# Graph layers of a four-block network: more edge gathers ahead of the sums, VectorE work by fours, no dummy matmuls

### What is the reference?

```python
h = (x @ W.T).reshape(n, heads, out_ch)
e = leaky_relu(alpha_src[src] + alpha_dst[dst], 0.2)
e = jnp.exp(e - m[dst])                       # m: segment_max of e (block 3: one maximum)
alpha = e / (segment_sum(e, dst) + eps)
out = segment_sum(alpha[:, :, None] * h[src], dst)
```

### Which lines change?

The gather ring is made of units of four tiles that may lie in several rooms. In the attention layers the columns of x and of normed x (`G.xT`, `G.xn`) serve as rooms: they are copied to DRAM in a table stage (`park`) and copied back in a summing stage (`back`), once the tiles that lay in them are summed. The slots filled ahead of the sums are then 32, 96, 76, 116 and 92 in attention layers 0 to 4. The 25 scatters move from the weight stage to the table stage, and four loads from GpSimd's queue to ScalarE's. VectorE makes one-hots and scales rows for four tiles in one instruction; the edge weights are copied behind the rows in the slot, so that one matmul does both products. In layer 0 VectorE scales two heads, not one, and three banks are used, not two. The matmuls of constants are gone.

```diff
-HOT, TB = 12, 4
+HB, TB = 3, 4
...
-                for t in range(T):
-                    pool.indirect_dma_start(fill[:, :], bass.IndirectOffsetOnAxis(ap=G.first_at[:, t:t + 1], axis=0),
-                                            AL[:, t, H:2 * H], None).then_inc(dmoved, 16)
-                pool.wait_ge(dmoved, 16 * T)
...
-                for g in range(CT):
-                    at = g * TT * 128
-                    pool.dma_start(dT[:, g, :, :], fill[at:at + TT * 128, :].rearrange("(t q) h -> t q h", t=TT)).then_inc(dload, 16)
-                if sums:
-                    for g in range(sums.slots):
-                        sums.gather(pool, g)
+                for g in range(sums.slots):
+                    sums.gather(pool, g)
...
+                for g in range(CT):
+                    at = g * TT * 128
+                    act.dma_start(L[:, g, :, :], fill[at:at + TT * 128, :].rearrange("(t q) h -> t q h", t=TT)).then_inc(dload, 16)
...
-    def __init__(self, G, s, table, W, H, TW, acc, slots, room=None):
-        self.G, self.table, self.W, self.H, self.TW, self.acc, self.slots = G, table, W, H, TW, acc, slots
+    def __init__(self, G, s, table, W, H, TW, acc, slots, rooms=(), lent=()):
+        self.G, self.table, self.W, self.H, self.TW, self.acc = G, table, W, H, TW, acc
         self.HT = TW.shape[2] if H else 0
         self.WH = W + self.HT
         self.wide = self.WH > 512
-        self.banks = 2 if self.wide else 5
+        self.banks = 3 if self.wide else 5
         self.C = W // H if H else W
-        self.split = 0 if H == 1 else 1 if self.wide else H // 2
-        width = self.WH if self.wide else W
-        if room is None:
-            self.R = s.sb("R", [128, slots, width])
-        else:
-            self.R = room[:, 0:slots * width].rearrange("p (u w) -> p u w", u=slots)
-        self.hot = [s.sb(f"hot{j}", [128, P]) for j in range(HOT)]
-        self.got = [s.sem(f"got{j}") for j in range(slots)]
+        self.split = 0 if H <= 1 else H // 2
+        four = TB * self.WH
+        self.units = [room[:, i * four:(i + 1) * four].rearrange("p (u w) -> p u w", u=TB)
+                      for room in list(lent) + list(rooms) for i in range(room.shape[1] // four)]
+        self.lent = TB * sum(room.shape[1] // four for room in lent)
+        for i in range(slots // TB):
+            self.units.append(s.sb(f"R{i}", [128, TB, self.WH]))
+        self.slots = TB * len(self.units)
+        self.hot = [s.sb(f"hot{j}", [128, TB, P]) for j in range(HB)]
...
+    def at(self, g):
+        ring = self.slots - self.lent
+        return (g, 0) if g < self.slots else (self.lent + (g - self.slots) % ring, 1 + (g - self.slots) // ring)
+
+    def row(self, g):
+        u = self.at(g)[0]
+        return self.units[u // TB][:, u % TB, :]
+
+    def free(self, eng, g):
+        if g >= self.slots:
+            eng.wait_ge(self.summed, g - (self.slots - self.lent) + 1)
...
-        if self.wide and g % TB == 0:
-            if g >= self.slots:
-                act.wait_ge(self.summed, g + TB - self.slots)
-            act.activation(self.R[:, u:u + TB, W:self.WH], self.TW[:, g:g + TB, :], ACT.Copy).then_inc(self.tails, 1)
...
+    def one_hots(self, v, b):
+        if b >= HB:
+            v.wait_ge(self.summed, (b - HB + 1) * TB)
+        v.tensor_tensor(self.hot[b % HB][:, :, :], self.G.iota[:, :].unsqueeze(1).to_broadcast([128, TB, P]),
+                        self.G.edges[:, b * TB:(b + 1) * TB, 2:3].bitcast(F32).to_broadcast([128, TB, P]),
                         ALU.is_equal).then_inc(self.hot_done, 1)
 
-    def scale(self, v, g):
-        if self.split:
-            self.landed(v, g)
-            r = self.R[:, g % self.slots, 0:self.split * self.C].rearrange("p (h c) -> p h c", h=self.split)
-            v.tensor_tensor(r, r, self.TW[:, g, 0:self.split].unsqueeze(2).to_broadcast([128, self.split, self.C]), ALU.mult).then_inc(self.low, 1)
+    def scale(self, v, b):
+        if not self.H:
+            return
+        g, n = b * TB, self.split
+        four = self.units[self.at(g)[0] // TB]
+        self.free(v, g + TB - 1)
+        v.tensor_copy(four[:, :, self.W:self.WH], self.TW[:, g:g + TB, :]).then_inc(self.tails, 1)
+        if n:
+            for j in range(TB):
+                self.landed(v, g + j)
+            r = four[:, :, 0:n * self.C].rearrange("p t (h c) -> p t h c", h=n)
+            v.tensor_tensor(r, r, self.TW[:, g:g + TB, 0:n].unsqueeze(3).to_broadcast([128, TB, n, self.C]), ALU.mult).then_inc(self.low, 1)
...
         if self.wide:
             for a in range(2):
-                mm = pe.matmul(self.G.PS[0:P, 2 * k + a, 0:half], self.hot[g % HOT][:, :], self.R[:, u, a * half:(a + 1) * half],
-                               start=True, stop=True)
+                mm = pe.matmul(self.G.PS[0:P, 2 * k + a, 0:half], hot, r[:, a * half:(a + 1) * half], start=True, stop=True)
         else:
-            if self.H:
-                pe.matmul(self.G.PS[0:P, k, self.W:self.WH], self.hot[g % HOT][:, :], self.TW[:, g, :], start=True, stop=True)
-            mm = pe.matmul(self.G.PS[0:P, k, 0:self.W], self.hot[g % HOT][:, :], self.R[:, u, :], start=True, stop=True)
+            mm = pe.matmul(self.G.PS[0:P, k, 0:self.WH], hot, r, start=True, stop=True)
...
-        if not self.wide:
-            keep_clock(pe, self.G)
...
+                if back:
+                    sp.wait_ge(sums.summed, sums.lent)
+                    for to, of in back:
+                        sp.dma_start(to, of).then_inc(restored, 16)
+                    sp.wait_ge(restored, 16 * len(back))
...
-                for g in range(3):
-                    sums.one_hot(v, g)
-                for g in range(ET):
-                    if g + 3 < ET:
-                        sums.one_hot(v, g + 3)
-                    sums.scale(v, g)
-                    if g:
-                        sums.add(v, g - 1)
-                    if ranking and g % 15 == 14 and g >= 30 and (g - 30) // 15 < T:
-                        ranking.step(v, (g - 30) // 15)
-                sums.add(v, ET - 1)
+                sums.one_hots(v, 0)
+                sums.one_hots(v, 1)
+                sums.scale(v, 0)
+                for b in range(NB):
+                    if b + 2 < NB:
+                        sums.one_hots(v, b + 2)
+                    if b + 1 < NB:
+                        sums.scale(v, b + 1)
+                    for g in range(b * TB, (b + 1) * TB):
+                        sums.add(v, g)
...
-                for _ in range(0 if sums.wide else 16):
-                    keep_clock(pe, G)
...
+                for to, of in park:
+                    sp.dma_start(to, of).then_inc(parked, 16)
                 store(sp, 0)
+                if park:
+                    sp.wait_ge(parked, 16 * len(park))
...
+                    if H:
+                        fill = G.fills[H]
+                        for t in range(T):
+                            pool.wait_ge(scores, t + 1)
+                            pool.indirect_dma_start(fill[:, :], bass.IndirectOffsetOnAxis(ap=G.first_at[:, t:t + 1], axis=0),
+                                                    AL[:, t, H:2 * H], None).then_inc(moved, 16)
+                        pool.wait_ge(moved, 16 * T)
...
-        gat(nc, G, 0, G.xn, KD, p("W1_T"), 512, 4, p("b1"), acc, 24, eps=1e-16)
+        xT, xn = flat3(G.xT), flat3(G.xn)
+        gat(nc, G, 0, G.xn, KD, p("W1_T"), 512, 4, p("b1"), acc, 8, eps=1e-16, rooms=(xT, xn), park=((G.kept[0], xT), (G.kept[1], xn)))
...
-        gat(nc, G, 1, h, 4, p("W2_T"), D, 1, p("b2"), acc2, 48, eps=1e-16, room=flat3(h), spare=acc[:, :, 260:388])
+        gat(nc, G, 1, h, 4, p("W2_T"), D, 1, p("b2"), acc2, 0, eps=1e-16, rooms=(flat3(h),), lent=(xT, xn),
+            back=((xT, G.kept[0]), (xn, G.kept[1])))
...
-            gat(nc, G, 2, G.xn, KD, p("W1"), D, 4, p("b1"), acc, 24, loops=True, room=room)
+            gat(nc, G, 2, G.xn, KD, p("W1"), D, 4, p("b1"), acc, 12, loops=True, rooms=(room, xn, xT),
+                park=((G.kept[0], xT), (G.kept[1], xn)))
...
-        gat(nc, G, 3, h, KD, p("W2"), D, 1, p("b2"), acc, 40, loops=True)
+        gat(nc, G, 3, h, KD, p("W2"), D, 1, p("b2"), acc, 44, loops=True, rooms=(room,), lent=(xT, xn),
+            back=((xT, G.kept[0]), (xn, G.kept[1])))
...
-            gat(nc, G, 4, G.xn, KD, p("gat_w_T"), D, 4, p("gat_b"), acc, 28, eps=1e-16, everywhere=True, room=room)
+            gat(nc, G, 4, G.xn, KD, p("gat_w_T"), D, 4, p("gat_b"), acc, 16, eps=1e-16, everywhere=True, rooms=(room,), lent=(xT, xn),
+                park=((G.kept[0], xT), (G.kept[1], xn)), back=((xT, G.kept[0]), (xn, G.kept[1])))
```

More of the change, by code:

```diff
@@ L2169, in _, with edge_weights @@
                 pool.wait_ge(moved, 16 * CT)
-def edge_weights(nc, G, AL, H, TW, loops, everywhere, sums, spare=None):
+def edge_weights(nc, G, AL, H, TW, loops, everywhere, sums):
     TH, RR, NQ = T * H, 4, ET // 4
@@ L2191, in edge_weights @@
         S1 = s.sb("S1", [128, ET, H])
```

(127 more changed lines are left out.)

### What did one profiled run look like?

One profiled execution on the slowest core, in us unless ns is written; L12 is line 12 of the kernel. 1 busy time (PEld: TensorE's weight loads), 2 busy tenths in 40 slices (PEclk: granted clock), 3 DMA queues, 4 the chain that ended last, 5 costly groups with the idle time before them and its releaser, 6 DMA issues. The chain is left out here.

```text
span 11029.6 us, 111181 instructions
## 1 busy us (share of the span) xinstructions
PE 7314.3 (66%) x31462; PEld 4706.5 (43%) x31462; DVE 5229.6 (47%) x12836; ACT 2746.5 (25%) x6151; POOL 3562.4 (32%) x3597
## 2 busy tenths in 40 slices
PE   5465666599567648758956763884837737856856
PEld 4452333344434435537734442562423325533434
DVE  6452246522667634541046563445549846552231
ACT  0011100022366313212224321321222214322211
POOL 2523256300256346420043644651110044630021
PEclk5557877799789867779977885776869968878968
DMA  3110033200256333214423323320000022320012
GB/s 93 36 32 12 14 92 88 55 35 18 87 161 175 87 98 89 64 31 159 152 79 89 88 63 111 90 74 2 14 26 0 10 84 86 88 56 9 7 50 81
DMA packets 439940, 740.63 MB, mean 67 GB/s; under 512 B 172477, under 2 KB 268699, under 8 KB 437425
## 3 DMA queue, kind: packets, MB, share of 16 engines
q0 software_dynamic: 182080, 437.26, 14.3%
q1 hardware_dynamic: 239123, 276.05, 8.0%
q10 hardware_dynamic: 18136, 20.19, 0.5%
HBM read 659.96 MB, written 72.93 MB: 66 GB/s over the span
## 5 line engine op out<-in xcount | busy, mean ns | idle before, releaser
L2490 DVE TENSOR_TENSOR acc<-acc,PS 125x256 f32 (+4 forms) x2080 | 883.7, 425 | 1496.0 <-PE PS L2512 925.8
L2448 POOL DMA_INDIRECT R<-table,edges x1248 | 1193.8, 957 | 940.3 <-PE PS L2512 304.7
L2511 PEld LDWEIGHTS PS<-TW,hot 128*125 128x125 f32 x3328 | 693.6, 231 | 977.5 <-issue 653.4
L2448 POOL DMA_INDIRECT room<-table,edges x832 | 803.3, 966 | 721.5 <-PE PS L2512 496.8
L2520 PE MATMUL PS<-iota_b,ident_b 128*128 128x500 bf16 x2160 | 966.1, 454 | 6.6 <-PEq L71 6.6
L2511 PE MATMUL PS<-TW,hot 128*125 128x1 f32 (+3 forms) x3328 | 592.8, 249 | 413.9 <-DVE room L2477 148.6
L2512 PE MATMUL PS<-R,hot 128*125 128x256 f32 x1664 | 707.9, 515 | 219.6 <-DVE hot L2470 131.3
L2268 PE MATMUL PS<-S,hotT 125*128 125x100 bf16 (+1 forms) x6240 | 370.8, 221 | 605.7 <-DVE hotT L2375 444.2
L2464 ACT ACTIVATE R<-R,TW 128x128 f32<-128x128 f32 (+1 forms) x1664 | 608.3, 419 | 505.8 <-DMA R<-table,edges 449.8
L2470 DVE TENSOR_TENSOR hot<-iota,edges 128x125 f32<-128x125 f32 x2496 | 706.8, 284 | 31.4 <-PEq L71 30.5
L2512 PE MATMUL PS<-room,hot 128*125 128x256 f32 x1664 | 671.5, 490 | 0.0
(11 more groups left out here) (705 smaller groups left out, 13290.8 us busy)
## 6 DMA issues: line engine op xcount, KB each, us to landing
rowb<-slo_row SPq DMA_DIRECT2D x260, 250.0 KB
W<-in_L_ffn_W1p SPq DMA_DIRECT2D x32, 1024.0 KB
W<-in_L_ffn_W2p SPq DMA_DIRECT2D x32, 1024.0 KB
near<-dst_row SPq DMA_DIRECT2D x98, 256.0 KB
R<-table,edges POOLq DMA_INDIRECT x1248
W<-in_L_ffn_w SPq DMA_DIRECT2D x16, 1024.0 KB
room<-table,edges POOLq DMA_INDIRECT x832
hib<-hi_mask SPq DMA_DIRECT2D x260, 50.0 KB
```

The source lines that it names most:

```text
L2448: pool.indirect_dma_start(self.R[:, u, 0:self.W], None, self.table[:, :], bass.IndirectOffsetOnAxis(ap=self.G.edges[:, g, 0:1], axis=0)).t ...
L2490: v.tensor_tensor(to, to, self.G.PS[0:P, k, 0:self.WH], ALU.add).then_inc(self.put, 1)
L2511: pe.matmul(self.G.PS[0:P, k, self.W:self.WH], self.hot[g % HOT][:, :], self.TW[:, g, :], start=True, stop=True)
```

### How long did it take before?

| what | value |
| --- | --- |
| time, median of 3 runs | 11050.73 us (11020.43 to 11052.33) |
| the profiled execution's own time | 11031.31 us |
| its span | 11029.6 us |
| TensorE busy | 7314.3 us (66%) |
| VectorE busy | 5229.6 us (47%) |
| ScalarE busy | 2746.5 us (25%) |
| GpSimd busy | 3562.4 us (32%) |
| granted TensorE clock, mean | 0.782 |

### What happened to the run time?

New time over old: 1.021, so slower.

The changed kernel takes 11271.95 us (median of 8 runs, 11264.86 to 11284.79), the kernel before 11043.33 us beside it: ratio 1.021, interval 1.0199 to 1.0221, so 2.1% or some 229 us slower. The forecast was 10940 us.

What follows compares the result with a forecast made beforehand. The prediction took GpSimd's gather floor, 1.26 us a tile, to bound the sums once consumers sped up. Sums -485, early gathers +315 and parking +60 gave -110 us: 10940 us, between 10710 and 11140, with chance 0.68 for faster.

Steps and rivals of the forecast that it cites:

- the ring full at the end: Summing stages: the gather ring is full at the end, read as consumers losing time in small stalls; no time given.
- Gathers ahead: Weight stages: each gather issued early costs the stage 1.16 us; 272 more of them, +315 us.
- Copies: Parking 6.4 MB in three table stages costs 20 us each, +60 us; copies back run under the sums.
- the largest term, 485 us off the six sums: Six summing stages: 95 us less in each of four, 65 in the first graph layer, 40 in the 512-wide one.
- GpSimd's floor of 1.26 us a tile: Summing stages: a gather takes GpSimd 0.96 us busy plus some 0.3 us to issue; sums would come near this.
- The 0.88 us seen behind the last gather: Sums after gathers stop: 17 additions in 15 us, taken to show that the consumers can go faster.
- Takes away TensorE's dummy matmuls (0.45 us a tile): Summing stages: removing them was counted among the savings that bring a tile near 1.26 us.
- The other side: Stalls stay, sums save 250 us in all, weight stages pay in full: some 11170 us; chance of slower 0.20.

### Why was the prediction wrong?

**The main cause: the long head start paid nothing back.** Forecast were sums so much faster that they would outweigh it. With the ring and the early gathers of before but the rest of the change, the kernel took 1.0043 of the time before; with the rooms, the up to 116 slots and the copies too it took 1.018; with the 272 further early gathers, which is the whole change, 1.021. That package costs 1.7% of the 2.1%. If TensorE's matmuls of constants (the dummies) are kept, it costs more (1.0131 against 0.9898, 2.3%). It costs in three ways.

- *Depth of the ring, 1.13%, some 125 us.* Gathers issued during the sums kept one pace, 1.48 to 1.51 us before the change and 1.50 to 1.57 us after it, however many slots there were, and the ring was full when the last was issued. So a deep ring adds its content to the end: in the 256-wide layer with 76 slots and 24 gathers ahead the sums took 679 us, 76 us of them after the last gather; with the ring held to 24 tiles they took 636 us, 28 us of them after it. The prediction saw the ring full at the end, but had no term for it.
- *Gathers ahead, 0.3%, 29 us (by ratios of two groups of runs whose intervals nearly touch).* Each cost the weight stage 1.26 us and saved the sums 1.12 us. While 24 gathers ran (30 us at 6850 us) no other engine did a thing: rows and masks didn't arrive. The prediction had this mechanism and nearly its size: 1.16 us each, +315 us; the stages grew by 288 us net of 59 us that they lost by the rest of the change, the scatters' move as it seems.
- *Copies, 0.24%, 26 us.* The intervals of these ratios overlap, but the table stages show the term too: they grew by 51 us, 26 us with the copies out and 25 us by the rest of the change, the scatters moved into them as it seems. Forecast were 60 us in all.

**The step that failed was the largest term, 485 us off the six sums.** They gave 109 us, and that by having fewer gathers left to do (304 us for the 272). The argument was that the consumers were held back by their own work, so that fewer and larger instructions would let them reach GpSimd's floor of 1.26 us a tile. But with the slots of before, two matmuls fewer per tile and one one-hot for four tiles, the sums were 72 us longer, not 485 us shorter. In the changed kernel a tile takes 0.85 us while no gather runs and on average 1.52 us while they do, and busy time saved on TensorE, or in VectorE's array, alters that little. The 0.88 us seen behind the last gather was read as what the consumers can do beside gathers all along. Beside them they keep it up only for the first few after a pause: 0.86 us a tile beside the first four gathers of a row, over 5 us from the thirteenth on, until the ring is full and GpSimd pauses again.

**"Takes away TensorE's dummy matmuls (0.45 us a tile)" had the wrong sign.** Put back at the slots of before they took 1.45% off the time (1.0043 to 0.9898), in the full change 0.8%; 0.45 us of TensorE's busy time per tile cost nothing. The obvious reason, TensorE's clock, is not the main one: dummies of 8 columns instead of 500 left the granted clock at 0.70, as without any, and kept the kernel at 0.992. Why one short instruction after each tile's matmul helps is open. What differs in the traces is the length of the unbroken rows: at the slots of before, in the sums of attention layers 1 to 4 together, 215 gathers were the thirteenth or a later one of their row without dummies, 49 with those of 8 columns, 1 with those of 500 and none in the kernel before.

**The work by fours did help.** With the dummies kept, it, the single matmul and the moved scatters bring 1.0% (0.9898), 80 us of it in the sums. VectorE's sequencer is on the path: eight satisfied waits more per tile cost 416 us, 21 ns each, and fixing at build time the block that a tile is added to, which leaves out four sequencer instructions per tile (and puts some products on other rows than the reference's), gained 271 us.

**The other side was named, but too narrowly.** The strongest way to a slower kernel, 11170 us, had the stalls staying and the sums still 250 us shorter. With the measured 109 us in place of 250 that scenario gives 11309 us (11043 - 109 + 315 + 60), near the 11272 measured; but it had no term for the ring's depth or the dummies, so that it comes so near is in part luck. The range ended at 11140 us because it gave the reading of the consumers' speed too much trust.

Where the hold-up arises isn't settled. In the trace before the change, the 30 us with 24 gathers in a weight stage carried these packets, and 30 us without gathers those:

```profile
DMA packets 1426, 3.45 MB, mean 115 GB/s; under 512 B 533, under 2 KB 533, under 8 KB 1426
q0 software_dynamic: 1152, 3.15, 35.4%
q1 hardware_dynamic: 274, 0.31, 3.1%
```

```profile
DMA packets 3345, 3.81 MB, mean 127 GB/s; under 512 B 1807, under 2 KB 1807, under 8 KB 3342
q1 hardware_dynamic: 3342, 3.77, 43.5%
...
q14 instruction: 1, 0.01, 0.1%
```

The hardware queue fell to a twelfth of its packets with the DMA engines busy for 0.39 of the time. The Trainium skill, "DMA: Bandwidth & Descriptors", section "Queues, rings and completion order", says that each DMA engine round-robins between the queues it has work for, packet by packet. Turns alone would have left the rows far more than that on engines that were mostly idle, so they were held up ahead of the engines or by another rule; the measurement decides. Instructions too are fetched through DMA queues, and a slow fetch could hold up a sequencer, but no run isolates it, and the counts speak against one slow fetch for each instruction of 0.7 us: in the sums of attention layer 2 the two instruction queues carried 42 packets in the changed kernel beside 197 sequencer instructions of over 0.4 us, and 56 packets before the change beside none. No run takes out by itself the coupling by fours either (VectorE scales the next four tiles before it adds).

The Trainium skill, "GPSIMD Engine Reference", section "Specifications", says that GpSimd shares its SBUF interfaces with VectorE, with contention where a VectorE instruction runs in a two-port mode or has two SBUF inputs. Here the trace agrees in part. The addition took 0.42 us and the one-hot of four tiles 0.67 us with and without gathers beside them, and in the sums of attention layer 2 the 49 gathers beside a one-hot, which has two SBUF inputs, took 0.96 us like those beside none. But the 93 gathers beside VectorE's copy of the weights or its scaling of four tiles took 1.13 us on average, which makes 16 us in that stage: far too little for the hold-up.

### What carries over to other kernels?

- Before moving transfers ahead, find out what they displace where they land: here a gather cost 1.26 us in the stage that took it and had cost 1.12 us in the stage that lost it.
- Speed measured after a transfer stream has ended isn't the speed beside it, and where a ring is full when the last transfer is issued, each slot more is a tile more to work off.
- Undo a change piece by piece: of this one the work by fours was worth 1.0%, and it was hidden under the removal of "useless" matmuls (0.8 to 1.45%) and the head start (1.7 to 2.3%).

### What did the runs show of the hardware?

- Indirect gathers of 128 rows kept a mean period of 1.5 us beside the consumers and 1.26 us in the weight stages, at 256 as at 512 columns: attention layer 0 gathers twice the bytes per tile and had the same pace (1.49 us before the change).
- VectorE kept up with gathers after each pause of theirs and nearly stood still in long unbroken rows of them: 0.86 us a tile beside the first four, over 5 us from the thirteenth on (attention layer 3, changed kernel).
- A stream of gathers all but stopped the hardware queue's loads (274 packets in 30 us against 3342), though the DMA engines were busy for 0.39 of the time.
- A matmul of 8 columns after each tile, with no use for its result, took some 1.2% off the whole kernel at an unchanged granted clock of 0.70.
